# Moving the tail of a small self attention and one exponential across the steps of a cross attention

### What is the reference?

```python
# x 16x56x128, ctx 16x1500x128; cross attention: 16 heads of 64; self attention: 16 heads of 8
x = x + cross_attention(layernorm(x), ctx, mask)          # softmax over 1500 keys, then Wo
y = layernorm(x)
h = rmsnorm(y) * ln1
q, k = rope(h @ wq), rope(h @ wk); v = h @ wv
scores = where(causal, q @ k.T / sqrt(8), min)            # 56 x 56 for each head
y = y + (softmax(scores) @ v) @ wo
h = rmsnorm(y) * ln2
x = x + y + moe(h)                                        # 8 experts, top 2
```

### Which lines change?

The self attention's scores, softmax, turns and weighing move to later units of the odd step, and its output's turn and projection move to units 0 to 3 of the next even step; the last odd step keeps the old places. The projection and the first parts of the next pair's self attention move by one unit. The exponential, the inverse and the normalisation of the seventh tile move from units 22, 23 and the step's end to units 1, 3 and 5 of the next step. The minima are joined ahead of the mask in the unit. The causal mask and its identity have 128 rows, with zeros below row 56, where they had 56.

```diff
-PROJECT_AT = (4, 5, 6, 7)
+PROJECT_AT = (5, 6, 7, 8)
-STATS_AT, NORM_AT, TURN_ROWS_AT, QK_AT, ROPE_AT, ROT_AT = 8, (10, 11, 13), 15, 18, 19, 20
-VALUES_AT, KEYS_AT, ATTEND_AT, TAKE_ATT_AT, TURN_ATT_AT, WEIGH_AT = 2, 3, (8, 9), (10, 12), (13, 15), 17
-TAKE_AO_AT, TURN_OUT_AT, OUT_AT = 18, 21, 23
+STATS_AT, NORM_AT, TURN_ROWS_AT, QK_AT, ROPE_AT, ROT_AT = 9, (11, 12, 14), 16, 19, 20, 21
+VALUES_AT, KEYS_AT = 2, 3
+TAIL = {"attend": (12, 13), "take_att": (14, 15), "turn_att": (18, 20), "weigh": 21, "take_ao": 22}
+TAIL_LAST = {"attend": (8, 9), "take_att": (10, 12), "turn_att": (13, 15), "weigh": 17, "take_ao": 18, "turn_out": 21, "out": 23}
+TURN_OUT_AT, OUT_AT, ADD_AT = 0, 2, 3
...
-        causal = kept("causal", [SQ, HALF], BF16)
-        ident_b = kept("ident_b", [SQ, ROWS], BF16)
+        causal = kept("causal", [128, HALF], BF16)
+        ident_b = kept("ident_b", [128, ROWS], BF16)
...
 # TensorE, self_attention, even steps
+                    if i and u == TURN_OUT_AT:
+                        turn_output(i - 1)
+                    if i and u == OUT_AT:
+                        project_output(i - 1)
...
 # ScalarE, step
+                    if b and u == 1 and not last:
+                        exponentials(b, TILES - 1)
-                    if u >= 4 and (u - 4) % NCH == 0 and (u - 4) // NCH < TILES:
+                    if u >= 4 and (u - 4) % NCH == 0 and (u - 4) // NCH < TILES - (b + 2 < B):
                         exponentials(b + 1, (u - 4) // NCH)
...
 # VectorE, step
                     low_part(UNITS * b + u)
+                    if u >= 3 and u % NCH == 0 and not last:
+                        join_minima(b + 1, u // NCH - 1)
                     if u < CHUNKS and not last:
                         mask_scores(b + 1, u)
...
-                    if u >= 3 and u % NCH == 0:
-                        join_minima(b + 1, u // NCH - 1)
-                    if u >= 5 and (u - 5) % NCH == 0:
+                    if b and u == 3:
+                        invert(b, TILES - 1)
+                    if u >= 5 and (u - 5) % NCH == 0 and (u - 5) // NCH < TILES - (b + 2 < B):
                         invert(b + 1, (u - 5) // NCH)
...
 # GpSimd, step
+                    if b and u == 5:
+                        normalise(n - 1)
                     if u == 23:
                         normalise(n + TILES - 2)
-                normalise(n + TILES - 1)
+                if b == B - 2:
+                    normalise(n + TILES - 1)
```

More of the change, by code:

```diff
@@ L347, in _ @@
                 sp.dma_start(c[:], t[name]).then_inc(s_small, 16)
-            sp.dma_start(att[0:SQ, 0:HH, :], t["causal"]).then_inc(s_small, 16)
+            sp.dma_start(att[:, 0:HH, :], t["causal"]).then_inc(s_small, 16)
             for b in range(B - 1):
@@ L488, in step @@
                     if b >= 2:
-                        self_attention(b, u)
+                        self_attention(b, u, TAIL_LAST if last else TAIL)
                     if last and u == TURN_0:
@@ L579, in project_output, with self_attention @@
                 nc.tensor.matmul(misc[0][0:ROWS, 0:D], aoT[:], attn_w["o"][:], start=True, stop=True).then_inc(s_wo, 1)
-            def self_attention(b, u):
+            def self_attention(b, u, at):
                 i = b // 2 - 1
                 if b % 2 == 0:
+                    if i and u == TURN_OUT_AT:
+                        turn_output(i - 1)
+                    if i and u == OUT_AT:
+                        project_output(i - 1)
                     if u == TURN_ROWS_AT:
@@ L591, in self_attention @@
                     values(i)
[L592 to L596, removed]
+                if u in at["attend"]:
+                    attend(i, at["attend"].index(u))
+                if u in at["turn_att"]:
+                    turn_attention(i, at["turn_att"].index(u))
+                if u == at["weigh"]:
                     weigh_values(i)
-                if u == TURN_OUT_AT:
+                if b == B - 1 and u == at["turn_out"]:
                     turn_output(i)
-                if u == OUT_AT:
+                if b == B - 1 and u == at["out"]:
                     project_output(i)
@@ L839, in set_up @@
                 act.wait_ge(s_small, 16 * SMALL)
-                nc.scalar.copy(causal[:], att[0:SQ, 0:HH, :]).then_inc(s_cast, 1)
-                nc.scalar.copy(ident_b[:, 0:ROW2], ident[0:SQ, 0:ROW2]).then_inc(s_cast, 1)
-                nc.scalar.copy(ident_b[:, ROW2:], ident[0:SQ, 0:SQ]).then_inc(s_cast, 1)
+                nc.scalar.copy(causal[:], att[:, 0:HH, :]).then_inc(s_cast, 1)
+                nc.scalar.copy(ident_b[:, 0:ROW2], ident[:, 0:ROW2]).then_inc(s_cast, 1)
+                nc.scalar.copy(ident_b[:, ROW2:], ident[:, 0:SQ]).then_inc(s_cast, 1)
                 nc.scalar.copy(v_heads[:, :, :, 2 * DA:],
@@ L876, in take_aoT, with self_attention @@
                 nc.scalar.copy(aoT[:], misc[1][:, 0:ROWS]).then_inc(s_aoT_sb, 1)
-            def self_attention(b, u):
+            def self_attention(b, u, at):
                 i = b // 2 - 1
                 if b % 2 == 0:
+                    if i and u == TURN_OUT_AT + 1:
+                        take_aoT(i - 1)
                     if u == TURN_ROWS_AT + 1:
@@ L885, in self_attention @@
                 for c in range(2):
-                    if u == TAKE_ATT_AT[c] + 2:
+                    if u == at["take_att"][c] + 2:
                         exponentials_a(i, c)
                 for c in range(2):
-                    if u == TURN_ATT_AT[c] + 1:
+                    if u == at["turn_att"][c] + 1:
                         take_attT(i, c)
-                if u == TURN_OUT_AT + 1:
+                if b == B - 1 and u == at["turn_out"] + 1:
                     take_aoT(i)
@@ L1354, in add_attention, with self_attention @@
                 squares(i)
-            def self_attention(b, u):
+            def self_attention(b, u, at):
                 i = b // 2 - 1
                 if b % 2 == 0:
-                    if u == 0 and i:
+                    if u == ADD_AT and i:
                         add_attention(i - 1)
@@ L1371, in self_attention @@
                 for c in range(2):
-                    if u == TAKE_ATT_AT[c]:
+                    if u == at["take_att"][c]:
                         maximum(i, c)
-                    if u == TAKE_ATT_AT[c] + 1:
+                    if u == at["take_att"][c] + 1:
                         subtract_max(i, c)
-                if u == TAKE_AO_AT:
+                if u == at["take_ao"]:
                     invert_sums(i)
-                if u == TAKE_AO_AT + 1:
+                if u == at["take_ao"] + 1:
                     take_ao(i)
@@ L1721, in _constants @@
     sin = np.tile(np.concatenate([-np.sin(angle), np.sin(angle)], axis=1), (2, HA)).T[:, :ROWS]
-    causal = np.where(np.arange(SQ)[None, :] > np.arange(SQ)[:, None], np.float32(-BIG), np.float32(0.0))
+    causal = np.zeros((128, SQ), np.float32)
+    causal[:SQ] = np.where(np.arange(SQ)[None, :] > np.arange(SQ)[:, None], np.float32(-BIG), np.float32(0.0))
     v_sel = np.zeros((2, SQ, HA // 2, 2, DA), np.float32)
@@ L1729, in _constants @@
     return {"cos": cos.astype(np.float32), "sin": sin.astype(np.float32),
-            "causal": np.tile(causal, (1, HH)).reshape(SQ, HH, SQ).astype(np.float32), "v_sel": v_sel.reshape(2 * SQ, D),
+            "causal": np.tile(causal, (1, HH)).reshape(128, HH, SQ).astype(np.float32), "v_sel": v_sel.reshape(2 * SQ, D),
             "head_sel": np.tile(np.repeat(np.eye(HG, dtype=np.float32), DA, axis=0), (HA // HG, 1)), "expert_sel": high_and_low,
```

### What did one profiled run look like?

How to read it: one execution, slowest core, us unless ns; L and a number is a source line. 1 busy time by engine, 2 the same in 40 slices (tenths; PEclk the granted TensorE clock), 3 DMA queues, 4 the chain that set the end, 5 groups by cost and what they waited for, 6 DMA issues and landing times. The chain is left out here.

```text
span 891.6 us, 15097 instructions
## 1 busy us (share of the span) xinstructions
PE 863.6 (97%) x5136; PEld 752.9 (84%) x5136; DVE 612.6 (69%) x1730; ACT 562.3 (63%) x1103; POOL 572.0 (64%) x516
## 2 busy tenths in 40 slices
PE   5989999999999999999999999999999999999997
PEld 4779888988898889888898889888988887878896
DVE  5577766767676767776776677766776676567655
ACT  3466674757576666656675667665757586665753
POOL 2666766874687477757675767577757664445654
PEclk9999999999999999999999999999999999999999
DMA  7141213131212121222222222221221130300000
GB/s 243 56 136 43 77 55 104 29 94 35 94 39 84 47 80 51 66 64 66 66 62 70 61 66 66 64 68 61 61 70 27 45 134 17 124 1 1 0 11 11
DMA packets 26694, 56.87 MB, mean 64 GB/s; under 512 B 3458, under 2 KB 20650, under 8 KB 26618
## 3 DMA queue, kind: packets, MB, share of 16 engines
q1 hardware_dynamic: 26618, 55.91, 19.9%
HBM read 55.44 MB, written 0.46 MB: 63 GB/s over the span
## 5 line engine op out<-in xcount | busy, mean ns | idle before, releaser
L1153 DVE TENSOR_TENSOR p_lo<-pT,p_hi 125x512 fp32r<-125x512 f32 (+1 forms) x384 | 238.3, 621 | 186.8 <-ACT p_hi L820 184.2
L820 ACT CAST p_hi<-pT 125x512 fp32r<-125x512 f32 (+1 forms) x384 | 203.4, 534 | 230.7 <-PE pT L445 229.8
L1573 POOL TENSOR_SCALAR p_rows<-p_rows,inv 128x1500 f32<-128x1500 f32 x112 | 171.5, 1531 | 176.1 <-DVE inv L1148 173.6
L1135 DVE CUSTOM_DVE_ANT_0 p_rows<-scores,bias_rows 128x500 f32<-128x500 f32 x336 | 224.8, 669 | 9.1 <-PE scores L434 9.0
L445 PEld LDWEIGHTS pT<-ident,p_rows 128*125 128x125 f32 x1344 | 193.9, 187 | 30.2 <-DVE p_lo L1153 12.7
L445 PE MATMUL pT<-ident,p_rows 128*125 128x128 f32 x1344 | 215.3, 276 | 4.2 <-DVE p_lo L1153 3.4
L811 ACT ACTIVATE p_rows<-p_rows,min_all 128x1500 f32<-128x1500 f32 x112 | 174.1, 1554 | 15.3 <-DVE min_all L1143 15.2
L1566 POOL TENSOR_SCALAR bias_rows<-raw_mask 128x1500 bf16<-128x1500 uint8 x112 | 161.4, 1441 | 21.4 <-DVE xn L1097 12.1
L432 PE MATMUL scores<-kT_hi,q_hi 128*128 128x500 f32 x336 | 159.0, 473 | 4.5 <-DVE min_part L1135 1.7
L460 PE MATMUL outT<-p_hi,v_hi 125*128 125x512 f32 (+1 forms) x384 | 147.2, 383 | 0.0
L462 PE MATMUL outT<-p_hi,v_lo 125*128 125x512 f32 (+1 forms) x384 | 140.5, 366 | 0.0
(11 more groups left out here) (216 smaller groups left out, 1183.0 us busy)
## 6 DMA issues: line engine op xcount, KB each, us to landing
raw_mask<-in_mask SPq DMA_DIRECT2D x112, 187.5 KB, 2.3
raw_kT<-in_ctxT SPq DMA_DIRECT2D x16, 750.0 KB, 4.2
raw_v<-in_ctx SPq DMA_DIRECT2D x16, 750.0 KB
up_raw<-in_w_up SPq DMA_DIRECT2D x4, 896.0 KB, 4.7
down_raw<-in_w_down SPq DMA_DIRECT2D x4, 448.0 KB, 5.7
w_q<-in_wqT SPq DMA_DIRECT2D x2, 256.0 KB, 4.5
w_k<-in_wkT SPq DMA_DIRECT2D x2, 256.0 KB, 5.4
w_vo<-in_wvT SPq DMA_DIRECT2D x1, 512.0 KB, 5.2
```

The source lines that it names most:

```text
L820: nc.scalar.copy(p_hi[n % NP][:, 0:cols], pT[n % 2][0:KT, 0:cols]).then_inc(s_p_hi, 1)
L1135: nc.vector.tensor_tensor_reduce(out=p_rows[n % SLOTS][:, c * CH:(c + 1) * CH], in0=scores[g % 2][0:TR, 0:CH], in1=bias_rows[n % MASKS][:, ...
L1153: nc.vector.tensor_tensor(p_lo[n % NP][:, 0:cols], pT[n % 2][0:KT, 0:cols], p_hi[n % NP][:, 0:cols], ALU.subtract).then_inc(s_p_lo, 1)
L1573: nc.gpsimd.tensor_scalar(p[:], p[:], inv[:, n:n + 1], 1.0, ALU.mult, ALU.mult).then_inc(s_p, 1)
```

### How fast was the old version?

| what | value |
|---|---|
| time, median of 3 runs | 892.46 us (889.42 to 894.01) |
| the profiled execution: its own time, its span | 893.58 us, 891.6 us |
| TensorE busy (granted clock 0.996) | 863.6 us, 97% |
| VectorE, ScalarE, GpSimd busy | 612.6, 562.3, 572.0 us |
| exponential of a tile, ScalarE (L811) | 112 times, mean 1554 ns |
| TensorE's `turn` (L445) idle for the low part (L1153) | 3.4 us in 8 waits |
| causal pass, 56 rows, 448 columns (L540) | 16 times, median 373 ns |

### What was expected?

The prediction took TensorE to bound the kernel, busy 863.6 of 891.6 us. Gains of 3.6 us in odd steps and 1.4 us in even steps sum to 5.0 us, giving 887.5 us, 8 times in 10 between 882.5 and 893.0.

### What happened to the run time?

The edit cost 0.55% of the run time.

| | before | after |
|---|---|---|
| time, median of 7 runs | 890.67 us (888.96 to 894.01) | 896.96 us (895.0 to 897.9) |
| ratio, 95% interval | | 1.0055 (1.0034 to 1.0077) |
| the profiled execution: its own time, its span | 893.58 us, 891.6 us | 896.96 us, 895.0 us |
| TensorE busy, mean granted clock | 863.6 us, 0.996 | 862.3 us, 0.989 |
| odd steps 3, 5, ... 13, unit 0 to unit 0 | 44.25 to 44.34 us | 44.11 to 44.13 in three, 45.17, 45.38, 45.57 in the others |

The kernel became 0.55% slower. The last two rows are read from the timeline of TensorE: from the first turn of a step to the first turn of the next one.

A forecast was written before the change was run, and what follows sets the result against it.

The forecast's parts named there:

- TensorE bounds the kernel, and about 1.1 us are lost around the end of each odd step: Unit 21 to the next step's unit 1: TensorE takes 5.66 us where its work makes 4.55, losing 1.1 us.
- The exponential of the seventh tile keeps ScalarE behind there: End of odd steps: ScalarE is busy for all 5.70 us; the change takes the last exponential, 1.55 us, out.
- The value matmuls wait 0.5 us for the copy of attT, so 0.6 us remain in each odd step: Unit 21 of odd steps: 0.5 us of new wait behind ScalarE, 0.6 us net gain in each of six, 3.6 us.
- Even steps gain 0.2 us each: End of even steps, filled with query folds: 0.2 us gained in each of seven, 1.4 us.
- Slower if the value matmuls wait 1.5 us and VectorE stalls the scores: 898 us: Odd steps: that wait plus 0.6 us stall in units 14 to 16 loses 1.0 us each; slower by over 0.5%: 0.13.
- The causal pass over 128 rows brings nothing: Causal pass: it streams the same columns from 128 rows, so nothing is gained.

### Why was the prediction wrong?

The forecast was 887.5 us, faster, with 882.5 to 893.0 as its range; the change took 896.96 us against 890.67 (the forecast started from 892.46 us, the median of the first three runs). The main cause of the slowdown is one new wait of TensorE. The self attention's sixteen value matmuls (its probabilities times its values), moved to unit 21 of odd steps, stand there for ScalarE's second copy of the turned probabilities, the tile attT. They wait 0.77 us in each of six odd steps, and in three of them in the profiled execution TensorE's granted clock then fell to half. With nothing changed but the two turns of these probabilities one unit earlier, so that the copy is made in unit 20, the kernel took 885.41 us, 11.5 us less, and in its profiled execution the clock fell in no odd step.

- *TensorE bounds the kernel, and about 1.1 us are lost around the end of each odd step.* Right. With the new wait taken away again, units 22 and 23, which have no scores, took 0.93 and 0.89 us where they took 1.12 and 1.17 before the change, and the odd step went from 44.33 to 43.07 us; some 0.3 us of that is the output's turn and projection, which moved to the next step.
- *The exponential of the seventh tile keeps ScalarE behind there.* Mostly wrong. That ScalarE was busy for the whole stretch (5.70 of 5.70 us) did not show which of its work was in the way. Moved alone, the exponential brought 1.5 us by the medians, and by the trace only the two units behind odd steps became shorter; the three units without scores stayed at 1.41, 1.13 and 1.17 us. TensorE's turns there wait for VectorE's subtractions behind ScalarE's casts of the turned pieces, and by the trace these casts stand behind the exponential of the sixth tile and the casts of the next keys, which the change left where they were. The rest of the gain came with the rest of the move; that it was the value matmuls, which give TensorE work while ScalarE catches up, is read from the traces and was not tried alone.
- *The value matmuls wait 0.5 us for the copy of attT, so 0.6 us remain in each odd step.* This step of the sum failed. The order on ScalarE was read rightly (sixth exponential, the keys' casts, then the copy), but the wait was 0.77 us, and unit 21 took 3.50 us against 2.46 us without it: 1.04 us in six steps, 6.2 us, twice the figure of the sum. By the records of step 7 the value matmuls start 0.94 us later in their unit than without the wait (402.44 - 400.65 against 398.19 - 397.34), as a matmul that need not wait starts before the one ahead of it has ended, and the next turn follows them 0.09 us later still. ScalarE's copy ran at 401.80 us, behind every cast that was queued ahead of it. The Trainium skill (TensorE: Matmul & The Clock Gate, section "Architectural detail: the array is 16× 32×32, not 1× 128×128") calls ScalarE's queue a strict FIFO; the trace agrees.
- *Not in the sum at all: the clock.* Behind the wait the granted clock was 0.50, the level of 1.2 GHz, for some three microseconds in three odd steps, and 1.00 in the other three. These steps took 45.17, 45.38 and 45.57 us against 44.12 us with the same wait at full clock, and unit 0 behind two of them was 0.23 and 0.45 us longer: some 4.4 us. In the profiled executions of the two kernels with this wait the clock fell in 7 of 12 such odd steps; in those of four kernels without it, the kernel before among them, in none of 24. The Trainium skill (the same page, "Part 1: The HAM clock gate") says that a hardware monitor sets the clock by how busy TensorE has been lately; these counts agree with it.
- *Even steps gain 0.2 us each.* Wrong in sign. The self attention's first parts moved by one unit, which the forecast took for neutral. So VectorE's rotation of queries and keys moved to unit 20, right ahead of unit 21, whose sixteen matmuls for the next queries (the query folds) write the PSUM bank that the rotation reads. The folds wait 0.33 us, and unit 21 takes 3.22 us where it took 2.63. With the wait at the value matmuls already gone, putting these parts back took another 2.4 us off, to 883.04 us; by the trace it is 0.4 to 0.5 us in each of the six even steps with a pair to rotate and a pair to fold. Put back without the other repair it took off only 1.4 us, too little to tell from nothing, and there the clock fell in four odd steps. Nor was there a gain to be had: with the parts put back, units 21 to 23 of even steps take 6.42 us where they took 6.41 before the change.
- *Slower if the value matmuls wait 1.5 us and VectorE stalls the scores: 898 us.* The time came near it by another way. No new wait of the scores appeared in the odd steps with the maxima in units 14 to 16, which took 1.65, 1.54 and 1.52 us.
- *The causal pass over 128 rows brings nothing.* Near enough: its median is 352 ns over 128 rows and 373 ns over 56. Units 12 to 14 with the two scoring parts take 1.81 us more than plain units of their kind, where units 8 to 10 took 1.99 us before; two passes account for 0.04 of these 0.18 us, and the rest was not tried alone.

The balance of the steps by the traces: 6.2 us for the wait, 4.4 us for the clock and some 2.7 us for the rotation, against about 7.6 us that the move itself brings in the odd steps, leave 5.7 us; the medians differ by 6.3. The spans of the two profiled executions differ by only 3.4 us, mostly as the first turn came at 49.53 us in that of the kernel before and at 47.21 us in that of the changed one. What stays open is why the clock fell behind some of six equal waits and not behind the others.

### What carries over to other kernels?

Before work is moved into an engine's slack, list what its inputs stand behind in the producer's queue at the new place: here a producer one unit earlier turned 0.55% slower into 0.7% faster. A schedule shifted "by one to make room" is a change of its own, and each shifted reader has to be held against the next writer of its buffer. On an engine that is 97% busy, price a new wait at more than its idle time: here six waits with 4.7 us of idle time cost some 10.6 us in the traces, 6.2 us in their own units and 4.4 us by the clock that fell behind three of them.

### What did the runs show of the hardware?

A single wait of 0.77 us of an otherwise full TensorE was followed, in three of six odd steps of one execution and four of six of another kernel's, by some three microseconds at a granted clock of 0.50 while TensorE was busy without a gap. The fall comes 1.6 to 2.4 us after the wait has ended, at the end of the sixteen small matmuls or just behind them, so it hits work that isn't near the cause. The mean granted clock, 0.989 in the profiled execution with these waits and 0.999 in the one without, does not measure them alone. In the former it also fell at 22 us, behind a wait of 2.58 us, and at 786 us, behind one of 1.55 us for GpSimd; the second of these waits is in all six profiled executions, the kernel before's too, and a fall followed it in three of them. And at 22 to 24 us of the latter the clock reads 1.00 while its score matmuls take 0.62 us each, as long as those of the former at a clock of 0.53.
